# Cross-attention: the product of memory rows and probabilities from batch 2 on as two fp32r matmuls of high and low parts, and half of the later queries in another bank

### What does this kernel compute?

```python
memory_proj = jnp.einsum('bme,de->bmd', memory, W_mem)
scores = jnp.einsum('bnd,bmd->bnm', hidden_states, memory_proj) / jnp.sqrt(jnp.float32(D))
attn = jax.nn.softmax(scores, axis=-1)
memory_context = jnp.einsum('bnm,bmd->bnd', attn, memory_proj)
gate_input = jnp.concatenate([hidden_states, memory_context], axis=-1)
gate = jax.nn.sigmoid(jnp.einsum('bnf,df->bnd', gate_input, W_gate) + b_gate)
fused = hidden_states + gate * memory_context
return _rmsnorm(fused, norm_w)
```

### Which lines change?

From batch 2 on, memory rows and transposed probabilities are each split into a fp32r high and low part. Low rows times high probabilities is one matmul of 112 columns; high rows times high and low probabilities side by side is one of 224 columns, whose two results lie side by side in the bank, and VectorE adds them with one more instruction. Batches 0 and 1 stay in fp32. Raw memory rows get two buffers in place of four, one of them in the memory of the query weights, and loads are issued one batch ahead. The high and low parts have one buffer each. The second half of the later queries goes to the context bank that is free instead of to `p_q`. Some instructions of ScalarE and VectorE change places.

```diff
@@ -22,6 +22,8 @@
 RING = 8 * N
 XN = 4
 RAW = 3
+RAW_N = 2
+WHOLE = 2
 SCORE_SCALE = float(D) ** -0.5
...
@@ -45,6 +47,10 @@
 def tile_gated(b):
 
     return tile_before(b - 1) if b > 1 else None
+
+
+
+Q_TILE = {QUERIES_OF[b]: tile_before(b) for b in QUERIES_OF}
...
@@ -83,7 +89,9 @@
         mem_t = sb("mem_t", [P, RAW, KE * M2])
         mem_t_hi = sb("mem_t_hi", [P, 2, KE * M2], F32R)
         mem_t_lo = sb("mem_t_lo", [P, 2, KE * M2], F32R)
-        mem_n = sb("mem_n", [P, GROUP, MT * E])
+        mem_n_even = sb("mem_n_even", [P, MT * E])
+        mem_n_hi = sb("mem_n_hi", [P, MT * E], F32R)
+        mem_n_lo = sb("mem_n_lo", [P, MT * E], F32R)
...
@@ -92,6 +100,8 @@
         probs = sb("probs", [P, 2, MT * P])
         aT_hi = sb("aT_hi", [P, KE, RING], F32R)
         aT_lo = sb("aT_lo", [P, KE, RING], F32R)
+
+        probsT = sb("probsT", [P, MT, 2, N], F32R)
...
@@ -99,11 +109,16 @@
 
         gated = wg[:, 0:2]
         x_nat = wg[:, KD:]
-        probsT = wq[:, :, :].rearrange("p k e -> p (k e)")[:, 0:2 * MT * N].rearrange("p (s n) -> p s n", s=2)
+        whole_probsT = wg[:, 0:WHOLE, 0:MT * N]
+        mem_n = [mem_n_even[:, :], wq[:, :, :].rearrange("p k e -> p (k e)")[:, 0:MT * E]]
+        a_rest = wq[:, KD - 1, 0:KE * N].rearrange("p (e n) -> p e n", e=KE)
 
         wg2_hi, wg2_lo = (part[:, :, R // 2:R // 2 + D] for part in (x_hi, x_lo))
 
         p_scores, p_probsT, p_aT, p_q = bank("p_scores"), bank("p_probsT"), bank("p_aT"), bank("p_q")
+
+        attended = p_aT[:, 0:2 * KE * N].rearrange("p (e h n) -> p e h n", e=KE, h=2)
+        blocks = p_probsT[:, 0:MT * N].rearrange("p (t n) -> p t n", t=MT)
         p_logit = [bank("p_logit0"), bank("p_logit1")]
         p_ctx = [bank("p_ctx0"), bank("p_ctx1")]
         p_ww = p_ctx
...
+
+        def q_bank(g, e):
+            return p_ctx[1 - Q_TILE[g] % 2] if e else p_q
...
@@ -154,9 +173,13 @@
                 sp.dma_start(mem_t[:, b % RAW], memT[b]).then_inc(ld_memT[b % RAW], 16)
 
             def load_memN(b):
-                if b >= GROUP:
-                    sp.wait_ge(aT_made, b - GROUP + 1)
-                sp.dma_start(mem_n[:, b % GROUP], memN[b]).then_inc(ld_memN[b % GROUP], 16)
+                if b >= RAW_N + WHOLE:
+                    sp.wait_ge(memN_ready, b - RAW_N - WHOLE + 1)
+                elif b >= RAW_N:
+                    sp.wait_ge(aT_made, b - RAW_N + 1)
+                elif b:
+                    sp.wait_ge(wq_lo_ok, KD)
+                sp.dma_start(mem_n[b % RAW_N], memN[b]).then_inc(ld_memN[b % RAW_N], 16)
...
@@ -194,10 +217,8 @@
             load_x(1)
             load_memT(3)
             sp.dma_start(bw[:, :, :], vecs).then_inc(ld_bw, 16)
-            load_memN(2)
             for t in range(XN):
                 load_rows(t)
-            load_memN(3)
             for b in range(1, B + 1):
                 gated_last = tile_gated(b)
                 if b + 3 < B:
@@ -206,8 +227,8 @@
                     load_x(2)
                 if b == 5:
                     load_x(3)
-                if b + 3 < B:
-                    load_memN(b + 3)
+                if b + 1 < B:
+                    load_memN(b + 1)
                 if gated_last is not None:
                     store(gated_last)
                     if gated_last + XN < T:
@@ -251,11 +272,14 @@
                              x_hi[:, k, cols], x_lo[:, k, cols], k == 0, k == KD - 1)
 
             def queries(g, e):
-                pe.wait_ge(q_ready, KE * g + e)
+                if e and Q_TILE[g]:
+                    pe.wait_ge(gated_made, Q_TILE[g])
+                if not e:
+                    pe.wait_ge(q_ready, KE * g)
                 for k in range(KD):
                     if e == 0:
                         pe.wait_ge(xs_lo_ok, KD * (g - 1) + k + 1)
-                    mm = q_part(g, e, k, p_q)
+                    mm = q_part(g, e, k, q_bank(g, e))
                 mm.then_inc(q_made, 1)
 
             def product_of_weights(k):
@@ -299,15 +323,27 @@
                 mm.then_inc(probsT_made, 1)
 
             def attend(b):
-                pe.wait_ge(ld_memN[b % GROUP], 16 * (b // GROUP + 1))
+                if b < WHOLE:
+                    pe.wait_ge(ld_memN[b], 16)
+                else:
+                    pe.wait_ge(memN_ready, b - WHOLE + 1)
                 if b:
                     pe.wait_ge(aT_ready, b)
                 pe.wait_ge(probsT_ready, b + 1)
                 for e in range(KE):
+                    both = p_aT[:, 2 * e * N:2 * (e + 1) * N]
                     for t in range(MT):
-                        mm = pe.matmul(p_aT[:, e * N:(e + 1) * N],
-                                       mem_n[:, b % GROUP, t * E + e * P:t * E + (e + 1) * P],
-                                       probsT[:, b % 2, t * N:(t + 1) * N], start=(t == 0), stop=(t == MT - 1))
+                        cols = slice(t * E + e * P, t * E + (e + 1) * P)
+                        if b < WHOLE:
+                            mm = pe.matmul(both[:, 0:N], mem_n[b][:, cols], whole_probsT[:, b, t * N:(t + 1) * N],
+                                           start=(t == 0), stop=(t == MT - 1))
+                            continue
+                        if t:
+                            pe.matmul(both[:, 0:N], mem_n_lo[:, cols], probsT[:, t, 0], start=False, stop=False)
+                        mm = pe.matmul(both, mem_n_hi[:, cols], probsT[:, t].rearrange("p h n -> p (h n)"),
+                                       start=(t == 0), stop=(t == MT - 1))
+                        if t == 0:
+                            pe.matmul(both[:, 0:N], mem_n_lo[:, cols], probsT[:, t, 0], start=False, stop=False)
                 mm.then_inc(aT_made, 1)
 
             def logits_from_x(t, ks):
@@ -338,6 +374,9 @@
             def context(t):
                 cols = slice(P * t % RING, P * t % RING + P)
                 pe.wait_ge(wc_lo_ok, 1)
+                for g in range(1, G):
+                    if t == Q_TILE[g] + 1:
+                        pe.wait_ge(q_ready, KE * (g + 1))
                 if t >= 2:
                     pe.wait_ge(gated_made, t - 1)
                 for e in range(KE):
@@ -422,7 +461,17 @@
                 act.wait_ge(aT_made, b + 1)
                 if b >= 8:
                     act.wait_ge(ctx_made, b - 7)
-                high(aT_hi[:, :, ring(b)], p_aT[:, 0:KE * N].rearrange("p (e n) -> p e n", e=KE), aT_hi_ready)
+                high(aT_hi[:, :, ring(b)], attended[:, :, 0], aT_hi_ready)
+
+            def high_probsT(b):
+                act.wait_ge(probsT_made, b + 1)
+                act.wait_ge(aT_made, b)
+                high(probsT[:, :, 0], blocks, probsT_hi_ready)
+
+            def high_memory_rows(b):
+                act.wait_ge(ld_memN[b % RAW_N], 16 * (b // RAW_N + 1))
+                act.wait_ge(aT_made, b)
+                high(mem_n_hi[:, :], mem_n[b % RAW_N], memN_hi_ready)
 
             def high_x(g, half):
                 act.wait_ge(ld_x[g], 16)
@@ -484,16 +533,22 @@
                 if b == 6:
                     high_q(2, 0, p_q)
                 high_a(b - 1)
+                if b + 2 < B:
+                    high_memory(b + 2)
+                if B - 3 < b < B:
+                    high_probsT(b)
                 if gated_last is not None:
                     square(gated_last)
-                if b + 2 < B:
-                    high_memory(b + 2)
+                if WHOLE <= b <= B - 3:
+                    high_probsT(b)
+                if WHOLE <= b < B:
+                    high_memory_rows(b)
                 if b in (2, 8):
                     high_q(QUERIES_OF[b], 0, p_q)
                 if before is not None:
                     tanh(before)
                 if b in QUERIES_OF:
-                    high_q(QUERIES_OF[b], 1, p_q)
+                    high_q(QUERIES_OF[b], 1, q_bank(QUERIES_OF[b], 1))
                 for g, half in HIGH_X_AT.get(b, ()):
                     high_x(g, half)
             square(T - 1)
@@ -517,8 +572,19 @@
                 low(ww_lo[:, e], p_ww[e][:, :], ww_hi[:, e], ww_hi_ok, e + 1, ww_lo_ok)
 
             def low_a(b):
-                low(aT_lo[:, :, ring(b)], p_aT[:, 0:KE * N].rearrange("p (e n) -> p e n", e=KE),
-                    aT_hi[:, :, ring(b)], aT_hi_ready, b + 1, aT_ready)
+                if b < WHOLE:
+                    low(aT_lo[:, :, ring(b)], attended[:, :, 0], aT_hi[:, :, ring(b)], aT_hi_ready, b + 1, aT_ready)
+                else:
+                    low(a_rest, attended[:, :, 0], aT_hi[:, :, ring(b)], aT_hi_ready, b + 1, rest_made)
+                    dve.wait_ge(rest_made, b - WHOLE + 1)
+                    nc.vector.tensor_tensor(aT_lo[:, :, ring(b)], attended[:, :, 1], a_rest, ALU.add)\
+                        .then_inc(aT_ready, 1)
+
+            def low_probsT(b):
+                low(probsT[:, :, 1], blocks, probsT[:, :, 0], probsT_hi_ready, b - WHOLE + 1, probsT_ready)
+
+            def low_memory_rows(b):
```

(28 more changed lines are left out.)

### What does the profiler show before the change?

The page is one execution under the profiler, slowest core; times in us unless marked ns, Lnnn a source line. Parts: engine busy times, 40 slices in busy tenths (PEclk is TensorE's granted clock), DMA queues, the critical chain, the costliest instruction groups (busy, mean ns, idle before and its releaser), DMA issues.

```text
span 158.7 us, 2285 instructions
## 1 busy us (share of the span) xinstructions
PE 150.0 (95%) x808; PEld 130.8 (82%) x808; DVE 95.8 (60%) x168; ACT 65.5 (41%) x139; POOL 46.9 (30%) x61
## 2 busy tenths in 40 slices
PE   7999999999999999999999999999999999999910
PEld 7888789889898988988889898989898989888800
DVE  0887999737767665673585637726565656345231
ACT  3787792524354344425515215415141424041320
POOL 1000008406636612360574004004031313132440
PEclk9999999999999999999999999999999999999995
DMA  4999999940336394534326343291354211201003
GB/s 149 384 414 407 415 399 394 411 189 2 103 121 210 107 354 169 163 99 183 122 89 205 127 163 99 79 331 48 137 179 150 66 64 53 90 0 66 0 0 132
DMA packets 11098, 27.27 MB, mean 172 GB/s; under 512 B 1232, under 2 KB 2256, under 8 KB 11088
## 3 DMA queue, kind: packets, MB, share of 16 engines
q1 hardware_dynamic: 10800, 26.68, 47.1%
q10 hardware_dynamic: 288, 0.46, 0.8%
HBM read 23.46 MB, written 3.67 MB: 171 GB/s over the span
## 4 chain that ended last, share of the span: by engine, by line
PE 94%; DVE 2%; POOL 1%; ACT 0%; POOLq 0%; issue 0%; ACTq 0%; DVEq 0%
PE p_aT L308 13%; PE p_logit L327 8%; PE p_logit L323 8%; PE p_logit L324 8%; PE p_logit L222 4%; PE p_ctx L223 4%; PE p_ctx L224 4%; PE p_ctx L222 4%; PE p_logit L224 4%; PE p_logit L223 4%; PE p_scores L282 3%; PE p_scores L289 3%; PE p_scores L284 3%; PE p_q L222 3%; PE p_q L223 3%; PE p_q L224 3%
## 5 line engine op out<-in xcount | busy, mean ns | idle before, releaser
L650 POOL TENSOR_TENSOR wg<-wg 128x512 f32<-128x512 f32 x14 | 17.8, 1274 | 52.2 <-DVE wg L559 52.2
L644 POOL TENSOR_TENSOR x_lo<-x_raw,x_hi 128x448 fp32r<-128x448 f32 x12 | 18.2, 1538 | 34.8 <-ACT x_hi L399 34.8
L444 ACT ACTIVATE wg<-wg 128x512 f32<-128x512 f32 x14 | 8.8, 632 | 40.8 <-DVE wg L554 40.8
L308 PE MATMUL p_aT<-wq,mem_n 128*128 128x112 f32 x192 | 24.0, 275 | 0.0
L323 PE MATMUL p_logit<-wg_hi,x_hi 128*128 128x512 f32 x56 | 23.3, 416 | 0.0
L308 PEld LDWEIGHTS p_aT<-wq,mem_n 128*128 128x128 f32 x192 | 22.8, 192 | 0.1
L324 PE MATMUL p_logit<-wg_hi,x_lo 128*128 128x512 f32 x56 | 22.0, 392 | 0.0
L505 DVE TENSOR_TENSOR mem_t_lo<-mem_t,mem_t_hi 128x752 fp32r<-128x752 f32 x16 | 15.0, 940 | 9.6 <-ACT mem_t_hi L399 9.6
L417 ACT ACTIVATE probs<-p_scores,neg_max 112x375 f32<-112x375 f32 x16 | 9.2, 573 | 24.0 <-DVE neg_max L531 24.0
L565 DVE SCALAR_TENSOR_TENSOR wg<-wg,rstd,bw 128x512 f32<-128x512 f32 x14 | 14.1, 1005 | 5.0 <-POOL rstd L657 3.5
L327 PE MATMUL p_logit<-wg_lo,x_hi 128*128 128x512 f32 x56 | 15.9, 394 | 0.1
(11 more groups left out here) (79 smaller groups left out, 283.4 us busy)
## 6 DMA issues: line engine op xcount, KB each, us to landing
mem_n<-memN SPq DMA_DIRECT2D x16, 384.0 KB, 4.2
mem_t<-memT SPq DMA_DIRECT2D x16, 376.0 KB, 4.6
wg<-xN SPq DMA_DIRECT2D x14, 256.0 KB, 2.7
out<-wg SPq DMA_DIRECT2D x14, 256.0 KB, 2.0
x_raw<-xT SPq DMA_DIRECT2D x3, 896.0 KB, 10.4
wg<-w_gateT SPq DMA_DIRECT2D x4, 512.0 KB, 6.8
wq<-w_mem SPq DMA_DIRECT2D x4, 128.0 KB, 3.7
wc<-w_memT SPq DMA_DIRECT2D x1, 512.0 KB, 9.9
```

Of the source, the lines that this page charges most:

```text
L308: mm = pe.matmul(p_aT[:, e * N:(e + 1) * N], mem_n[:, b % GROUP, t * E + e * P:t * E + (e + 1) * P], probsT[:, b % 2, t * N:(t + 1) * N], ...
L644: nc.gpsimd.tensor_tensor(x_lo[:, k, cols], x_raw[:, g % 2, k], f32(x_hi[:, k, cols]), ALU.subtract).then_inc(xs_lo_ok, 1)
L650: nc.gpsimd.tensor_tensor(x_nat[:, t % XN], x_nat[:, t % XN], gated[:, t % 2], ALU.add).then_inc(fused, 1)
```

### What were the times without the change?

| what | value |
|---|---|
| median of 3 runs | 161.18 us (160.54 to 161.5) |
| the profiled execution | 160.46 us, its span 158.7 us |
| TensorE (PE) busy | 150.0 us, 95% of the span, 808 matmul records |
| PE weight loads busy | 130.8 us, 808 records |
| VectorE (DVE), ScalarE (ACT), GpSimd (POOL) busy | 95.8, 65.5, 46.9 us |
| chain that ended last | PE 94%, DVE 2%, POOL 1% |
| attend (L308) | 192 matmul records, 24.0 us busy |

### What happened to the run time?

Run time stayed within half a per cent, up by 0.38%.

The changed kernel takes 161.69 us (median; 161.2 to 162.05), the kernel before 160.93 beside it on the same chips: ratio 1.0038, 95% interval 1.0022 to 1.0054, so 0.4% slower: small, but clear of the noise. The profiled execution has a span of 159.4 us (158.7 before).

The account below looks back on a forecast made before the run. The prediction took TensorE, 95% busy, to bound the kernel and summed 161.2 - 0.3 (attention) + 0.8 (new waits) = 161.7 us. It gave no single range, but alternatives of 163.0 and 157.5 to 158.5 us.

Parts of the forecast that it names:

- Each matmul lasts as long as its load: In the attention from batch 2 on: each short fp32r matmul takes its 128-column load's 110 ns, 1.32 us against 1.34.
- the gain of 0.3 us from it: TensorE's attention over 14 batches: twelve loads of 0.110 us against 1.34 us before, about -0.3 us in all.
- A wait for the memory rows in the shortest iteration: Between the two attentions of the shortest iteration: 4.2 us of ScalarE and VectorE work against 4.1 us available.
- ScalarE's five pieces of 3.3 us: ScalarE's queue behind an attention: 0.36 + 0.83 + 0.83 + 0.45 + 0.83 us, followed by VectorE's 0.94, 4.2 us together.
- The price of the new pieces: High and low parts plus one more addition: some 1.3 us a batch each on ScalarE and VectorE.
- Startup and tail stay: Before the first attention and at the kernel's end: no change in time.
- The 0.8 us for new waits: Whole kernel: new waits counted at +0.1 to +1 us, entered in the sum as +0.8 us.
- The other bank for half of the later queries: Query products: the other bank gives at most the 0.3 us of one wait.
- Several iterations waiting 0.2 us each for the memory rows: Strongest way to a slower end: several iterations wait 0.2 us each, giving 163.0 us; no chance stated.
- Loads hidden fully behind the streams: Attention: 112-column loads overlap fully, 1.0 us an attention, giving 157.5 to 158.5 us; no chance stated.

### Why was the prediction right?

The time forecast was 161.7 us, a rise of 0.5 from 161.2; measured were 161.69, and 160.93 for the kernel before beside it, a rise of 0.76. That the time was met to the hundredth is luck: the kernel before was taken 0.25 us too high, the rise 0.26 too low.

**The main cause.** Two things make the outcome. First, the change takes nothing from TensorE, which bounds the kernel. An attention was twelve weight loads of 128 columns and is twelve weight loads of 128 columns, and each costs 0.11 us, whether 112 or 224 columns stream behind it. With the 112-column matmuls widened to 224 columns they stayed 0.11 us apart and the kernel took 161.83 us; with the loads cut to 64 columns the attention fell from 1.42 to 1.04 us (first matmul to the next product's) and the kernel to 157.28. Ordinary iterations last 8.21 to 8.26 us in both kernels. Second, what is slower is the one extra VectorE instruction that adds the two halves of the attended rows. Without it the kernel takes 160.92 us, as the kernel before (ratio 0.9991, 0.9969 to 1.0014). The timelines with and without it differ by 0.24 us in each of three places, 0.7 us in all: the attention of the shortest iteration, which waits 0.29 us for VectorE's queue, and the logits of the last two. Against that stand 0.2 us that the other bank for the queries gives back; the rest of the rise, 0.2 us, is made of small differences (0.09 us before the first attention, 0.07 us more in the shortest iteration, the others 0.04 or less).

**Each matmul lasts as long as its load (right); the gain of 0.3 us from it (wrong in size).** The prediction took 0.110 us for a load from one place of the trace where two loads followed each other with little work left in the array, and 12 x 0.110 = 1.32 us against 1.34 before, 0.3 us over 14 batches. The loads of the changed kernel start 0.112 us apart in the median, exactly as before, and from the first load to the next product's an attention takes 1.34 us in both kernels. So nothing was gained: an iteration went from 8.24 to 8.25. A difference of 2 ns a load was finer than the two start times that the 0.110 was read from.

The Trainium skill, "TensorE: Matmul & The Clock Gate", section "LDWEIGHTS (loading the stationary operand)", gives a load's time as its columns divided by 1.2, in ns; by that an estimate is 107 ns for 128 columns and 53 for 64. The attentions of this case agree within some 5% for 128 columns (mostly 111 or 112 ns), and with 64 columns a step behind 112 streamed columns is 0.05 to 0.06 us. The transposes of the probabilities do not agree: behind their loads of 112 rows and 128 columns the next load starts after 95 to 101 ns. The section "Back-to-back issue gap" of the same page has about 81 ns for sustained pairs of a load and a matmul of 128 streamed columns; no attention here, in fp32 or fp32r, came under 108 ns a load of 128 columns, and the measurement decides.

**A wait for the memory rows in the shortest iteration (right in place, the queue another).** Forecast was that ScalarE's five pieces of 3.3 us and then VectorE's 0.94, 4.2 us, do not fit the 4.1 us between two attentions; and that the new waits are 0.1 to 1 us in all, of which the sum took 0.8. TensorE waited 0.29 us there for just that low part. The queue that was late was VectorE's, not ScalarE's, whose part had been ready 0.28 us before VectorE turned to it: the normalisation took 1.31 us in place of 0.42, because its new place in the order lies under an addition by GpSimd. Putting the order back removed that (mean 464 ns in place of 945), but the time stayed at 161.73 us: the gate then stood ahead of the low part of the attended rows, and in the profiled execution TensorE came 0.5 us later one iteration earlier. The forecast path itself is there, and it is small: without VectorE's addition the shortest iteration is still 0.07 us longer than in the kernel before, and there VectorE waits for ScalarE's high part; that is near the 0.1 by which 4.2 exceeds 4.1. The price of the new pieces, some 1.3 us a batch on each engine, held as well: their records add up to 1.3 us on ScalarE and, less the copy that fell away, 1.4 on VectorE.

**"Startup and tail stay" (wrong for the tail).** The attended rows' low part now takes two instructions of 0.39 us, and only six logit matmuls cover it in the last two iterations. That is 0.5 of the 0.7 us. The 0.8 us for new waits was chosen within 0.1 to 1 without a row that gave it, and came close; of its places the prediction knew one of three, and not the instruction behind them. That the size came out is in part luck.

**The other bank for half of the later queries is worth at most 0.3 us (right, as far as it can be told).** The kernel before with the bank alone took 160.76 us, 0.3 less (ratio 0.9979, 0.9961 to 0.9997); its trace shows 0.13 of it. It was left out of the sum; in the changed kernel the distance between the attentions of batches 1 and 2 is 0.19 us shorter.

**The two other outcomes.** Several iterations waiting 0.2 us each for the memory rows, for 163.0 us, did not come: one iteration waits. Loads hidden fully behind the streams, for 157.5 to 158.5 us, did not come either, by the 0.11 us between loads. Its range lies a little above its own terms, since 14 x (1.34 - 1.0) = 4.7 us off 161.2 and 0.8 of waits give 157.3; with loads of 64 columns the kernel took 157.28 us and the attention the 1.04 us of this outcome.

### What carries over to other kernels?

Before you shorten the streams of a matmul, look at how far apart the weight loads start: if that distance does not change with the streamed columns, shorter streams gain nothing, and a split into parts with the same number of loads is free at best. Then look at the iterations with the least work on the bounding engine, the shortest one and the last ones: here one short instruction added to another engine's queue was hidden everywhere else and showed there. A new order of a queue that cures one wait should be read over the whole loop, since it may open the next.

### What did the hardware show besides?

- VectorE's multiplication of the probabilities (112x375, fp32, in place) takes 415 ns when GpSimd is idle, which is also its median in the kernel before, and a median of 1132 ns in its new place, up to 1316, with GpSimd's addition of 128x512 running beside it for 1.29 us. In all eleven cases of the changed kernel where it started 0.2 to 0.7 us after a large GpSimd instruction, it ended 0.21 to 0.22 us behind the end of that instruction. GpSimd's small instruction on the means went from 190 to 716 ns in the mean. The Trainium skill, "SBUF — State Buffer", section "Who interferes with whom", says that VectorE and GpSimd share a pair of ports, that `tensor_scalar` can use it, and that the one that issues second waits for the whole instruction of the other. The trace agrees in the main: 0.42 us alone, 1.31 beside the addition, with the end tied to the addition's; but 0.21 us behind it is half of what a start from there would need.
- With weight loads of 64 columns in plain fp32, the first one starts 0.19 us after the last transpose and the full one behind them 0.28 us after the last of them, and the kernel took 163.32 us, 1.3% more than before; in the changed kernel, with fp32r, the same narrowing gained 2.7% (157.28 against 161.69 us). The cause is open.
- The transposes' loads of 112 rows and 128 columns are followed by the next load after 95 to 101 ns, the attention's of 128 rows and 128 columns after 112 in the median. The cause is open.
